# Expert transfers issued by GpSimd, and the first layer's routing ahead of its attention

**Profiler page.** How to read it: one execution, slowest core, us unless ns; L and a number is a source line. 1 busy time by engine, 2 the same in 40 slices (tenths; PEclk the granted TensorE clock), 3 DMA queues, 4 the chain that set the end, 5 groups by cost and what they waited for, 6 DMA issues and landing times.

```text
span 825.9 us, 16301 instructions
## 1 busy us (share of the span) xinstructions
PE 512.0 (62%) x6899; PEld 370.4 (45%) x6904; DVE 330.4 (40%) x760; ACT 260.1 (31%) x349; POOL 125.5 (15%) x142
## 2 busy tenths in 40 slices
PE   4235307575676764707778877547888898825745
PEld 3223206354454643404344445335657766712633
DVE  5235524336352362317766456304522432101141
ACT  3002202344553451303424233101462354123412
POOL 4312500000000000341020111430100110043001
PEclk9556557867796676855756567555989999775757
DMA  7720273704454235140254214034623442210010
GB/s 213 99 49 14 60 121 109 172 34 97 124 154 96 72 48 106 33 66 2 29 77 60 38 30 56 27 92 109 166 72 97 142 141 80 82 36 23 2 37 16
DMA packets 49553, 63.58 MB, mean 77 GB/s; under 512 B 9396, under 2 KB 41012, under 8 KB 49460
## 3 DMA queue, kind: packets, MB, share of 16 engines
q1 hardware_dynamic: 46440, 55.97, 30.1%
q0 software_dynamic: 3040, 6.56, 3.2%
HBM read 38.33 MB, written 8.26 MB: 56 GB/s over the span
## 4 chain that ended last, share of the span: by engine, by line
PE 36%; issue 20%; DVE 17%; SPq 8%; ACT 7%; DMA 6%; POOL 3%; another core or an unknown queue 3%; ACTq 0%; DVEq 0%; POOLq 0%
DMA xg<-sorted_x 6%; SPq L298 5%; PE ps_turn L357 4%; PE ps_turn L348 3%; PE ps_proj L616 2%; PE ps_proj L767 2%; PE ps_score L696 2%; PE ps_proj L741 2%; DVE tsum L1201 2%; DVE xn L384 2%; PE ps_score L724 2%; POOL moe L1466 2%; PE ps_score L759 2%; PE ps_proj L658 2%
## 5 line engine op out<-in xcount | busy, mean ns | idle before, releaser
L1198 DVE TENSOR_REDUCE gm<-ps_score 128x8 f32<-128x1024 f32 x32 | 39.1, 1223 | 136.9 <-ACT pT L907 134.7
L916 ACT ACTIVATE pT<-ps_score 128x1024 f32<-128x1024 f32 x64 | 65.6, 1025 | 45.2 <-PE ps_score L724 31.8
L391 POOL TENSOR_TENSOR ys<-ys,wblock 128x256 f32<-128x256 f32 x24 | 17.4, 726 | 398.0 <-ACT ys L376 398.0
L357 PE MATMUL ps_turn<-wblock,xn 128*128 128x128 f32 x384 | 62.1, 328 | 4.8 <-ACT xn L370 4.8
L1291 DVE TENSOR_REDUCE gm<-ps_score 128x16 f32<-128x1024 f32 x32 | 39.1, 1221 | 58.2 <-PE ps_score L696 58.2
L357 PEld LDWEIGHTS ps_turn<-wblock,xn 128*128 128x128 f32 x384 | 57.8, 238 | 9.5 <-ACT xn L370 7.1
L348 PE MATMUL ps_turn<-xgT,wblock 128*128 128x128 f32 x384 | 59.2, 319 | 0.6 <-ACT xgT L365 0.6
L348 PEld LDWEIGHTS ps_turn<-xgT,wblock 128*128 128x128 f32 x384 | 55.8, 230 | 4.4 <-issue 2.8
L907 ACT ACTIVATE pT<-ps_score 128x1024 f32<-128x1024 f32 x32 | 32.6, 1022 | 74.3 <-PE ps_score L553 43.5
L370 ACT ACTIVATE xn<-xn 128x1024 f32<-128x1024 f32 x24 | 25.4, 1058 | 84.5 <-DVE xn L384 84.5
L340 PE MATMUL ps_turn<-first,xg 128*128 128x128 f32 x48 | 11.8, 336 | 63.4 <-DMA xg<-sorted_x 63.4
(11 more groups left out here) (294 smaller groups left out, 1008.9 us busy)
## 6 DMA issues: line engine op xcount, KB each, us to landing
wblock<-in_L_we SPq DMA_DIRECT2D x48, 578.0 KB, 4.5
qT<-xs SPq DMA_DIRECT2D x48, 64.0 KB
xg<-sorted_x SPq DMA_DIRECT2D x24, 128.0 KB, 5.7
sorted_y<-ys SPq DMA_DIRECT2D x24, 128.0 KB, 2.0
q2raw<-xn SPq DMA_DIRECT2D x48, 64.0 KB
eq<-xs SPq DMA_DIRECT2D x36, 64.0 KB
ek<-xl SPq DMA_DIRECT2D x36, 64.0 KB
sorted_x<-moe POOLq DMA_DIRECT2D x2, 768.0 KB, 6.3
```

Of the source, the lines that this page charges most:

```text
L357: ins = te.matmul(EX[:, n * P:(n + 1) * P], hT[:, n, c * P:(c + 1) * P], w2[:, 2 * (g % 2) + n, c * D:(c + 1) * D], start=(c == 0), stop=( ...
L916: nc.scalar.activation(pT[:, n % 2, :], SLOT[PLACE["p2", L, b, u]], ACT.Exp).then_inc(s.p, 1)
L1198: nc.vector.tensor_reduce(gmx[b % 2][:, t, :].rearrange("p (a r) -> p a r", a=2)[:, :, 4 * hf:4 * hf + 4], SLOT[PLACE["p1", 0, b, n]].rear ...
```

**Timings so far.**

- median of 3 runs: 823.69 us (822.81 to 831.57)
- the profiled execution's own time: 827.7 us
- its span: 825.9 us
- busy: PE / DVE / ACT / POOL: 512.0 / 330.4 / 260.1 / 125.5 us
- mean granted TensorE clock: 0.70 of full speed
- bytes moved: 63.58 MB, mean 77 GB/s
- chain that ended last, by engine: PE 36%, issue 20%, DVE 17%, SyncE's queue 8%, ACT 7%, DMA 6%, POOL 3%

**Computes.**

```python
x = L0_attn_x                                  # (4, 512, 128)
xn = _layernorm(x)
s = _L0_attn_ref(xn, ...)                      # 16 heads of 8, window 64, fitness weights, softmax
g = _silu(_L0_ffn_ref(xn, ...))                # one expert of 8 per token, by the gate's top 2
x = x + s * g
xn = _layernorm(x)
s = _L1_attn_ref(xn, ...)                      # windowed attention, blended, then an MLP
g = _silu(_L1_ffn_ref(xn, ...))                # one expert of 8 per token, by argmax
x = x + s * g

def _L0_ffn_ref(x, gate_w, gate_b, w1, b1, w2, b2):
    logits = flat_x @ gate_w + gate_b
    _, topk_idx = jax.lax.top_k(logits, TOP_K)
    e_star = jnp.max(topk_idx, axis=-1)
    for i in range(NUM_EXPERTS):
        h = jax.nn.gelu(flat_x @ w1[i] + b1[i], approximate=False)
        y = h @ w2[i] + b2[i]
        out = jnp.where((e_star == i)[:, None], y, out)
    return (TOP_K * out)
```

**Change tried.** GpSimd, not SyncE, issues the experts' loads and stores: the store right behind the bias that it adds itself, one step behind the group instead of two, and the load of the group after next with it. The first loads of layer 0 stand in step 2 of period 1 instead of step 6, and all 12 groups of the layer stand one step earlier. The routing of the first layer (`keep_gates`, `pick_expert`, `tile_experts`, `positions` on VectorE, `count_routes` on TensorE) and the folding of the second layer's biases stand ahead of period 1. GpSimd scatters the tokens before it scales the second layer's weights. SyncE issues the loads of the constants `third` and `edges` before the first packing, whose wait is for VectorE. On ScalarE a group's `act_hidden` moves behind the attention's copies of the same step.

```diff
--- before.py
+++ after.py
@@ -49,10 +49,10 @@
     return STEPS * p + k
 
 
-GROUP_AT = [at(1, 7), at(1, 9), at(2, 0), at(2, 2), at(2, 4), at(2, 6), at(2, 8), at(2, 10), at(3, 1), at(3, 3), at(3, 5), at(3, 7),
+GROUP_AT = [at(1, 6), at(1, 8), at(1, 10), at(2, 1), at(2, 3), at(2, 5), at(2, 7), at(2, 9), at(3, 0), at(3, 2), at(3, 4), at(3, 6),
             at(7, 2), at(7, 4), at(7, 6), at(7, 8), at(7, 10), at(8, 1), at(8, 3), at(8, 5), at(8, 7), at(8, 9), at(9, 0), at(9, 2)]
 GROUP = {s: g for g, s in enumerate(GROUP_AT)}
-FIRST_LOADS = {at(1, 6): 0, at(7, 0): 1}
+FIRST_LOADS = {at(1, 2): 0, at(7, 0): 1}
 JOIN_AT = [at(4, 2), at(4, 8), at(5, 4), at(6, 2)]
 JOIN = {s: c for c, s in enumerate(JOIN_AT)}
 PROJECT_AT = [at(4, 5), at(5, 1), at(6, 0), at(7, 0)]
@@ -318,19 +318,19 @@
                 self.down, self.y, self.y_biased = sem("x_down"), sem("x_y"), sem("x_y_biased")
                 self.stored = sem("x_stored")
 
-            def load(self, sp, g):
+            def load(self, po, g):
                 L, i = g // NG, g % NG
                 for n in range(2):
                     j, k = 2 * i + n, 2 * (g % 2) + n
-                    e = sp.value_load(expert[0:1, j:j + 1], min_val=0, max_val=NE - 1)
-                    sp.dma_start(wblock[:, k, :], a[f"L{L}_we"][bass.ds(e * P, P), :]).then_inc(self.loaded[g % 2], 16)
-                sp.dma_start(xg[:, 2 * (g % 2):2 * (g % 2) + 2, :],
+                    e = po.value_load(expert[0:1, j:j + 1], min_val=0, max_val=NE - 1)
+                    po.dma_start(wblock[:, k, :], a[f"L{L}_we"][bass.ds(e * P, P), :]).then_inc(self.loaded[g % 2], 16)
+                po.dma_start(xg[:, 2 * (g % 2):2 * (g % 2) + 2, :],
                              sorted_x[2 * i * P:2 * (i + 1) * P, :].rearrange("(n p) d -> p n d", p=P)).then_inc(self.loaded[g % 2], 16)
 
-            def store(self, sp, g):
+            def store(self, po, g):
                 i = g % NG
-                sp.wait_ge(self.y_biased, g + 1)
-                sp.dma_start(sorted_y[2 * i * P:2 * (i + 1) * P, :].rearrange("(n p) d -> p n d", p=P),
+                po.wait_ge(self.y_biased, g + 1)
+                po.dma_start(sorted_y[2 * i * P:2 * (i + 1) * P, :].rearrange("(n p) d -> p n d", p=P),
                              ys[:, 2 * (g % 2):2 * (g % 2) + 2, :]).then_inc(self.stored, 16)
 
             def pe_turn(self, te, g, turn_bank):
@@ -782,6 +782,9 @@
             turn_norm(0, 3)
             gates(0, 2)
             gates(0, 3)
+            fold_biases()
+            count_routes(0)
+            out_bias()
             for p in PERIODS:
                 b0, b1, c = p - 1, p - 5, p - 7
                 for k in range(STEPS):
@@ -813,11 +816,6 @@
                         project_out(g1, 1, b1 - 1, 0)
                     if 0 <= b1 - 2 < B and k < 3:
                         project_out(g1, 1, b1 - 2, 1 + k)
-                    if s == at(1, 0):
-                        fold_biases()
-                    if s == at(1, 1):
-                        out_bias()
-                        count_routes(0)
                     if 1 <= b0 + 1 < B:
                         if k < 2:
                             project0(b0 + 1, k)
@@ -1007,8 +1005,6 @@
                             keep_in1(n, s - PROJECT_AT[n])
                     if 0 <= b1 < B and k in (2, 4):
                         keep_values1(b1, k // 2 - 1)
-                    if s in GROUP:
-                        ex.act_hidden(ac, GROUP[s])
                     if 0 <= c < B:
                         if k == 5:
                             mlp_keep_turned(c)
@@ -1024,6 +1020,8 @@
                             keep_head(g1, b1 - 1, u // 2 - 2)
                         if u in (2, 4, 6):
                             keep_context(g1, b1 - 1, u // 2 - 1)
+                    if s in GROUP:
+                        ex.act_hidden(ac, GROUP[s])
                     if 0 <= b0 - 2 < B and k == 0:
                         keep_head(f, b0 - 2, 3)
                     if 0 <= b1 - 2 < B and k in (0, 1):
@@ -1363,6 +1361,12 @@
             rms_inverse(0)
             normalise(0, 0)
             normalise(0, 1)
+            keep_gates(0)
+            pick_expert(0)
+            keep_folded()
+            got = tile_experts(0)
+            positions(got)
+            keep_out_bias()
             for p in PERIODS:
                 b0, b1, c = p - 1, p - 5, p - 7
                 for k in range(STEPS):
@@ -1387,15 +1391,6 @@
                         keep_out1(b1 - 1, 0)
                     if 0 <= b1 - 2 < B and k < 3:
                         keep_out1(b1 - 2, 1 + k)
-                    if s == at(1, 0):
-                        keep_gates(0)
-                        pick_expert(0)
-                        keep_folded()
-                    if s == at(1, 1):
-                        keep_out_bias()
-                        got = tile_experts(0)
-                    if s == at(1, 2):
-                        positions(got)
                     if 1 <= b0 + 1 < B:
                         if k == 2:
                             mean_square(b0 + 1)
@@ -1511,18 +1506,28 @@
                 po.dma_start(sorted_x[h * (NXT // 2) * P:(h + 1) * (NXT // 2) * P, :].rearrange("(n p) d -> p n d", p=P),
                              moe[:, 0:NXT // 2 * D].rearrange("p (n d) -> p n d", d=D)).then_inc(filled, 16)
             pack(po, K0[0], kh, K_TERMS, f.kpart, 0, f.kld0)
+            po.wait_ge(filled, 32)
+            scatter(0)
             po.wait_ge(g1.folded, 1)
             ln = W["L1_ln"]
             for w_, z in ((W["L1_wqk"], 0), (W["L1_wv"], 0), (W["L1_mw1"], 2)):
                 nc.gpsimd.tensor_scalar(w_, w_, ln[:, z:z + 1], None, ALU.mult).then_inc(g1.scaled, 1)
-            po.wait_ge(filled, 32)
-            scatter(0)
             for p in PERIODS:
                 c = p - 7
                 for k in range(STEPS):
                     s = at(p, k)
+                    if s in FIRST_LOADS:
+                        L = FIRST_LOADS[s]
+                        po.wait_ge(r_exp, L + 1)
+                        po.wait_ge(r_sorted, 16 * NTT * (L + 1))
+                        ex.load(po, NG * L)
+                        ex.load(po, NG * L + 1)
                     if s - 1 in GROUP:
-                        ex.pool_bias(po, GROUP[s - 1])
+                        g = GROUP[s - 1]
+                        ex.pool_bias(po, g)
+                        ex.store(po, g)
+                        if g % NG + 2 < NG:
+                            ex.load(po, g + 2)
                     if s - 1 == GROUP_AT[NG - 1]:
                         gather(0)
                     if s in JOIN:
@@ -1602,9 +1607,9 @@
             for kp in K0[0:3]:
                 for par in range(2):
                     sp.dma_start(kp[64 * par + SPLIT:64 * par + SPLIT + 3, :, :], a["ones3"].bitcast(BF16)).then_inc(ones_in, 16)
-            pack0(0, 0)
             load_blob("third")
             load_blob("edges")
+            pack0(0, 0)
             for p in PERIODS:
                 b0, b1, c = p - 1, p - 5, p - 7
                 for k in range(STEPS):
@@ -1618,17 +1623,6 @@
                         sp.wait_ge(f.spread, B)
                         for par in range(2):
                             sp.dma_start(shp[64 * par + 6:64 * par + 7, :, :], a["one_row"].bitcast(BF16)).then_inc(g1.row, 16)
-                    if s in FIRST_LOADS:
-                        L = FIRST_LOADS[s]
-                        sp.wait_ge(r_exp, L + 1)
-                        sp.wait_ge(r_sorted, 16 * NTT * (L + 1))
-                        ex.load(sp, NG * L)
-                        ex.load(sp, NG * L + 1)
-                    if s - 2 in GROUP:
-                        g = GROUP[s - 2]
-                        ex.store(sp, g)
-                        if g % NG + 2 < NG:
-                            ex.load(sp, g + 2)
                     if 0 <= b0 < B and k == 10:
                         pack_fit(b0)
                     if 0 <= b1 < B and k == 10:
```

**Forecast.** The prediction took the kernel to be bound, where the change acts, by stalls early in the engines' shared step list, not by an engine. Gains of 12 + 26 + 22 = 60 us gave 824 - 60 = 764 us, 8 in 10 between 736 and 798.

**Outcome.** Run time went down by 9.8%.

| | before | changed |
|---|---|---|
| median of 10 runs | 828.1 us | 750.33 us (740.99 to 757.01) |
| ratio | 1 | 0.902, 95% interval 0.8968 to 0.9072 |
| the same two kernels on another chip | 822.18 us | 748.57 us, ratio 0.912 (0.9048 to 0.9193) |
| span of the execution shown | 825.9 us | 742.8 us |
| busy PE / DVE / ACT / POOL | 512.0 / 330.4 / 260.1 / 125.5 us | 496.7 / 330.0 / 259.3 / 187.0 us |

The changed kernel is faster by about 9 to 10%.

A forecast was written before the change was run, and what follows sets the result against it.

The forecast's parts named there:

- the routing's 12 us of VectorE leave the path: Period 1: routing and folding, moved ahead into VectorE's idle stretch ending at 49 us, take about 12 us off the path.
- the 26 us wait for the first tokens goes as well: First group: with positions at about 42 us, tokens arrive near 75 us, before TensorE needs them; its 26.1 us wait goes.
- The sum of the two terms: Start of the kernel: 12 us of routing and folding plus the 26 us wait for the first group's tokens.
- 22 of the other 37.3 us of waits go: Later token waits over both layers: loads issued about a step earlier on GpSimd remove 22 of 37.3 us.
- GpSimd as issuer: Experts' loads: they stood behind SyncE's packing; on GpSimd they are issued about a step earlier, counted as 22 us.
- GpSimd can bear the issues: GpSimd takes over about 96 issues near 1 us each, being busy only 125 us of 826.
- The way to the slower side: GpSimd's transfers become late, 24 groups wait about 3 us more, start's 38 us given back: 834 us; slower by over 1%: 0.03.

**Why the prediction was right, and where it was off.**

The main cause of the measured outcome: before the change the loads of the first layer's groups were issued late, because they stood in SyncE's program behind packing transfers of the attention and behind what these wait for, and because the routing stood behind the first scores. TensorE's waits for a group's tokens in the first layer fell from 60.3 to 7.7 us. That is 52.6 us of the 83.1 between the two profiled executions. A further 15.3 us is TensorE's own busy time (512.0 to 496.7 us, at a mean granted clock of 0.70 and then 0.73).

The forecast was 764 us, a gain of 60 on 824; 750.3 us were measured, 77.8 below the median of 828.1 beside it, and 73.6 us were gained on another chip. So the mechanism was right for the most part, and the sum was too small.

- **That the routing's 12 us of VectorE leave the path.** The prediction said that routing fits into the idle stretch before the first scores and that period 1 gets shorter by about 12 us. It fits: VectorE routes from 28.7 to 41.3 us, and the first scores come no later. With the routing, the folding, the constants and the scatter moved and nothing else, the kernel took 0.985 of the time before, 12 us less, and its first group came 14.0 us earlier (112.2 against 126.3 us). Not all of this is the routing: the first scores came 5.8 us earlier (43.4 against 49.2 us), and with the routing alone put back into period 1 of the changed kernel they still came at 44.4. By these rows an estimate of about 5 us belongs to the constants ahead of the first packing, for which the prediction had no term, and about 9 to the routing.
- **That the 26 us wait for the first tokens goes as well, since the positions come early.** The sum of the two terms was 38 us and 42.7 us were measured up to the first group, but this step named only half the cause. With the early routing and the loads in their old place on SyncE the wait stayed, 27.3 us: the tokens were sorted by about 62 us, but SyncE stood at its packing until VectorE's input came at 82 us, issued 24 transfers, and issued the load at 100.8. With the early place of the loads and the routing put back, the first group started at 110.0 us, 16.3 us gained. Each half alone gives 14 to 16 us, both together 43. The load needs two things, sorted tokens and an issuer that has reached it, and the later of the two decides.
- **That 22 of the other 37.3 us of waits go, "over both layers".** In the first layer the waits behind the first group fell from 34.2 to 7.7 us, by 26.5, so the size was about right. The place was not: the second layer had only 3.1 us of them, before and nearly so after (3.0 us).
- **That this comes from GpSimd as issuer.** This was the weak step. With SyncE issuing at the new steps the kernel took 0.919 of the time before, against 0.902 and 0.912 for the changed kernel in two measurements: the engine is worth at most 1.7 points and perhaps nothing. With SyncE issuing two steps behind a group, as before the change, it took 0.946. What counts is what stands ahead of the load in the issuer's list. The Trainium skill's page "DMA: Bandwidth & Descriptors", section "Issuing engines are not separate DMA queues", says that initiating DMAs on several engines only saves the sequencer's time, "which is usually small relative to the DMA itself". Both halves fit these runs as far as one transfer goes: one packing issue took SyncE 0.65 us, while a token load lands in 5.7. But 24 of them in a row ahead of the first group's load make 15.7 us.
- **TensorE's own busy time was given no term.** Between the first and the last group of the first layer the kernel gained 37.2 us. Of these 23.9 are less idle time: 26.5 us less for tokens and 7.5 less for the attention's context, against 7.1 more for the group's hidden layer and 5.1 more for the attention's heads, the rest small. The other 13.3 are TensorE's busy time, 124.5 and then 111.2 us for nearly the same instructions (1190 and 1165), at a granted clock of 0.75 and then 0.83. Behind the long waits the clock is at its lower level (shown in the last section), so a wait that goes takes some slow busy time with it. That explanation is read from the rows and no run tested it apart. It is the largest part of what the forecast fell short by: of the 23.1 us that the two executions lie apart beyond the 60 forecast, 13.3 are this busy time, 4.7 the start, 1.9 more idle time gone between the groups, and 3.2 come behind the last group.
- **ScalarE's order was given no term either.** With the old order put back the kernel took 0.923 of the time before, 1.1 to 2.1 points more than the changed kernel; the smaller of the two isn't clear of the noise. TensorE's waits for the attention's context between first and last group are 12.4 us with the old order and 0.5 with the new.
- **That GpSimd can bear the issues.** Its busy time rose by 61.5 us for 96 loads and stores, 0.64 us each where about 1 us was counted, and the loads came 3.9 to 4.6 us behind the bias for every group. The way to the slower side, late GpSimd transfers, did not come about. Its 834 us don't follow from its terms either: 24 groups with 3 us more are 72 us, and with the 38 us of the start given back only 22 us of gain stand against them, so they make 824 + 50 = 874 us. The Trainium skill's page "DMA: Bandwidth & Descriptors", section "Latency and other measured facts", gives about 600 ns to the first byte for transfers of the hardware generator and about 1 us for GpSimd's. The trace shows the token loads landing after 5.7 us from either, the weight blocks after 4.5 us from SyncE and 4.8 from GpSimd, so such a difference would be hidden in them or is that small.

Left open: the true size of ScalarE's order and of the engine, which lie within 2 points; what the constants ahead of the first packing are worth by themselves beyond the estimate above; and what moving the 12 groups one step earlier is worth, which no run took apart.

**What to carry to other kernels.**

When a transfer lands late, look first at the time between the event that frees its buffer and its issue; if that time jumps for some instances (3.4 to 3.8 us here for most, 12 to 21 us for four), look at what stands ahead of it in the issuer's list, both the issues and what they wait for. Moving the issue ahead of the blocking batch did nearly as much here as moving it to another engine. A wait that hangs on two things, of which the later decides, gives its full gain only when both are moved, so two experiments, each with one half, have to be read together. Where a long wait of TensorE goes, count on less busy time behind it too, and read the granted clock beside the idle time. Among small copies of one engine it is worth trying to put the one in front for which the bound engine waits next; here that gave 1 to 2 points, near the noise.

**What the runs showed of the hardware.**

TensorE runs slowly for some microseconds behind a long wait. Windows of the kernel before around the wait of 12.0 us that ends at 210.4 us (columns: window, its length, busy us and instructions of PE, PEld, DVE, ACT and POOL, granted clock, DMA share, GB/s):

```profile
198.00:202.00 4.00, 0.39 (x4) 0.20 (x2) 2.93 (x3) 1.81 (x4) 0.72 (x1) 1.00 0.58 115
...
206.00:210.00 4.00, 0.00 (x0) 0.00 (x0) 0.00 (x0) 0.00 (x0) 0.00 (x0) 0.50 0.78 172
210.00:214.00 4.00, 3.61 (x42) 2.10 (x42) 0.55 (x2) 1.41 (x2) 0.00 (x0) 0.52 0.61 132
214.00:218.00 4.00, 4.00 (x70) 2.85 (x61) 2.73 (x3) 2.31 (x2) 0.00 (x0) 1.00 0.89 281
```

The granted clock was at full speed (its level of 2.4 GHz) when the wait began, at half (1.2 GHz) while TensorE stood idle and for most of the next 4 us of work, and then full again. The two turnings of a group's tokens took 0.69 us behind the waits that ended at 126.3 and 210.4 us, at a clock of 0.50, and 0.38 us at 181.7 and 224.6 us, at a clock of 1.00.

While GpSimd scatters 16 tiles row by row, the other engines can all stand still for some microseconds. The windows of the changed kernel from 48 to 60 us, with the same columns:

```profile
48.00:52.00 4.00, 2.99 (x46) 1.31 (x44) 1.84 (x2) 0.97 (x2) 3.09 (x4) 0.88 0.14 49
52.00:56.00 4.00, 0.00 (x0) 0.00 (x0) 0.00 (x0) 0.00 (x0) 3.05 (x4) 0.97 0.14 49
56.00:60.00 4.00, 0.77 (x15) 0.77 (x15) 2.35 (x2) 2.29 (x3) 2.88 (x3) 0.50 0.14 49
```

No instruction of TensorE, VectorE or ScalarE ran from 52 to 56 us with the DMA engines at 14%. ScalarE starts again first, at 56.4 us, after 7.4 us that the profile puts down to "remote", and TensorE's wait is put down to nothing that the profile knows:

```profile
PE ps_proj L512 <- issue: 9.9, 2, 8.2
```

The kernel before has such a stretch while GpSimd gathers the first layer's results, from 349 to 367 us, with the DMA engines busy for 54%; TensorE was busy for 1.42 us in it and VectorE not at all. What the engines wait for there was not tested, nor whether these stretches have a share in the difference told above.
